# Eight short pieces for VectorE's table of the late expert tiles, in place of three blocks

## The edit

The late table's instructions stay as they are and keep their order. They are cut into eight parts, and `tile_steps` makes the parts that it is given between `turned_out(j + 2)` and `result(j - 1)`: part 0 in step 7, parts 1 and 2 in step 8, 3 and 4 in step 9, 5 and 6 in step 10, and 7 in step 11. The early table goes through the same parts, in the places it had. The diff, cut to the places where parts begin and to the callers:

```diff
@@ table(late, total, part)
                         made_one(dve.tensor_tensor(over[:], count[:].unsqueeze(2).to_broadcast([P, NE, T]), k.rep(starts, NE),
                                                    ALU.is_gt))
+                    elif part == 1:
                         all_made()
                         made_one(dve.reduce_sum(used[:], over[:], AX))
...
                         made_one(dve.tensor_tensor_scan(end[:], k.cst[:, C_ONES:C_ONES + NE], used[:], 0.0, ALU.mult, ALU.add))
-                    elif part == 1:
+                    elif part == 2:
...
                         if late:
                             made_one(dve.tensor_tensor(shifted[:], taken[:], base[:], ALU.subtract))
-                            all_made()
+                    elif part == 3:
+                        all_made()
+                        if late:
                             made_one(dve.tensor_scalar(shifted[:], shifted[:], float(P), None, ALU.mult))
...
+                    elif part == 4:
                         all_made()
                         made_one(dve.tensor_copy(k.expert_i[:, at], expert[:, at]))
                         made_one(dve.tensor_tensor(shift_step[:, 0:NE - 1], shifted[:, 1:NE], shifted[:, 0:NE - 1], ALU.subtract))
-                    else:
+                    elif part == 5:
...
+                    elif part == 6:
+                        steps, rooms = own[:, 0:n, 0:NE - 1], room_of[:, 0:n, 0:NE - 1]
                         all_made()
                         made_one(dve.reduce_sum(begin[:, at], steps, AX))
...
                             return
+                    else:
                         made_one(dve.scalar_tensor_tensor(offset[:, at], last_row[:, at], limit[:, 0:1], begin[:, at],
                                                           ALU.add, ALU.min))
...
-                            table(False, d_ot[:, 2, at:at + NE], 0)
+                            for part in range(2):
+                                table(False, d_ot[:, 2, at:at + NE], part)
                         if kt == 1 and n == NB - 1:
-                            table(False, None, 1)
-                            table(False, None, 2)
+                            for part in range(2, 7):
+                                table(False, None, part)
...
-                def tile_steps(j):
+                def tile_steps(j, *parts):
                     if j + 2 < MT:
                         turned_out(j + 2)
+                    for part in parts:
+                        table(True, ring[2][:, P + C * NE:P + C * NE + NE], part)
                     result(j - 1)
...
                 tile_steps(6)
                 placed(B - 1)
-                total = ring[2][:, P + C * NE:P + C * NE + NE]
-                table(True, total, 0)
-                tile_steps(7)
-                table(True, total, 1)
-                tile_steps(8)
-                table(True, total, 2)
-                for j in range(9, MT):
+                tile_steps(7, 0)
+                tile_steps(8, 1, 2)
+                tile_steps(9, 3, 4)
+                tile_steps(10, 5, 6)
+                tile_steps(11, 7)
+                for j in range(12, MT):
                     tile_steps(j)
                 result(MT - 1)
```

## The program it belongs to

```python
def _moe_mlp(x, gate_w, gate_b, w1, w2):
    xf = x.reshape(b * n, d)                       # 8 * 512 tokens in all, d = 128
    logits = xf @ gate_w + gate_b                  # 8 experts
    one_hot = jax.nn.one_hot(jnp.argmax(logits, axis=-1), E, dtype=xf.dtype)
    h = jax.nn.gelu(jnp.einsum('td,edh->teh', xf, w1), approximate=True)
    y = jnp.einsum('teh,ehd->ted', h, w2)
    return jnp.einsum('te,ted->td', one_hot, y).reshape(b, n, d)
...
x = x + gb * _L0_ffn_ref(h, ...)
```

## The kernel as it stood

| | |
|---|---|
| time, median of 3 runs | 689.46 us (688.08 to 689.87) |
| profiled execution, its own time | 690.73 us |
| its span | 688.9 us |
| TensorE (PE) busy | 615.9 us, 89% |
| VectorE (DVE) busy | 586.3 us, 85% |
| ScalarE (ACT) busy | 503.4 us, 73% |
| chain that ended last, by engine | PE 53%, ACT 20%, DVE 11% |

### Profiler output for the unedited kernel

The page is one execution under the profiler, slowest core; times in us unless marked ns, Lnnn a source line. Parts: engine busy times, 40 slices in busy tenths (PEclk is TensorE's granted clock), DMA queues, the critical chain, the costliest instruction groups (busy, mean ns, idle before and its releaser), DMA issues.

```text
span 688.9 us, 16395 instructions
## 1 busy us (share of the span) xinstructions
PE 615.9 (89%) x5313; PEld 308.2 (45%) x5313; DVE 586.3 (85%) x1481; ACT 503.4 (73%) x1079; POOL 414.9 (60%) x931
## 2 busy tenths in 40 slices
PE   4688789988877898899999999999999999899994
PEld 3355556665544222223233232332323322589993
DVE  6886999998877988899999999999999994776552
ACT  3653777788655378888888888888888889755661
POOL 4411567667655743436676887887877862566553
PEclk9998999999999589999999999999999999999998
DMA  6564143335354121137120301203012010456510
GB/s 182 154 236 131 38 131 125 121 126 184 115 162 139 47 92 47 47 97 240 35 61 2 116 25 48 81 13 116 24 41 89 13 47 22 141 172 182 159 34 9
DMA packets 42899, 66.25 MB, mean 96 GB/s; under 512 B 7948, under 2 KB 36335, under 8 KB 39808
## 3 DMA queue, kind: packets, MB, share of 16 engines
q1 hardware_dynamic: 39232, 56.73, 27.8%
q0 software_dynamic: 3296, 8.41, 3.4%
q10 hardware_dynamic: 288, 0.07, 0.0%
HBM read 41.64 MB, written 22.26 MB: 93 GB/s over the span
## 4 chain that ended last, share of the span: by engine, by line
PE 53%; ACT 20%; DVE 11%; issue 6%; SPq 5%; POOL 3%; DMA 2%; ACTq 0%; POOLq 0%; DVEq 0%
PE bank L1118 12%; ACT arena L2082 10%; PE pair L1107 8%; PE bank L1079 7%; PE pair L1366 4%; DVE arena L1619 3%; DVE arena L1437 2%; PE bank L1129 2%; PE pair L1375 2%; PE bank L1375 2%; ACT arena L2051 2%; PE pair L1159 2%; PE bank L960 1%; PE pair L1079 1%; POOL arena L683 1%
## 5 line engine op out<-in xcount | busy, mean ns | idle before, releaser
L2082 ACT ACTIVATE arena<-pair 128x512 f32<-128x512 f32 x506 | 278.1, 603 | 52.6 <-PE pair L1107 50.6
L1619 DVE TENSOR_REDUCE arena<-bank 128x1 f32<-128x512 f32 x388 | 251.4, 682 | 10.1 <-PE bank L1079 7.1
L1107 PE MATMUL pair<-q_stack,k_stack 64*128 64x512 bf16 x506 | 158.1, 386 | 5.9 <-ACT arena L2082 5.1
L1079 PE MATMUL bank<-k_stack,q_stack 63*128 63x512 bf16 x388 | 136.6, 396 | 8.9 <-DVE arena L1619 4.8
L1118 PE MATMUL bank<-arena,values 128*9 128x512 f32 x1024 | 134.5, 597 | 1.6 <-ACT arena L2082 1.5
L1437 DVE TENSOR_TENSOR arena<-bank,cst 128x512 f32<-128x512 f32 x128 | 82.0, 682 | 16.5 <-PE bank L946 16.1
L1619 DVE TENSOR_REDUCE arena<-pair 128x1 f32<-128x512 f32 x124 | 84.3, 680 | 2.4 <-PE pair L1079 2.0
L748 POOL TENSOR_TENSOR arena<-arena 128x32 f32<-128x32 f32 (+6 forms) x312 | 68.4, 219 | 24.4
L1079 PEld LDWEIGHTS bank<-k_stack,q_stack 63*128 63x128 bf16 x388 | 33.1, 93 | 110.1 <-ACT arena L2087 24.8
L1107 PEld LDWEIGHTS pair<-q_stack,k_stack 64*128 64x128 bf16 x506 | 40.6, 93 | 47.4 <-ACT arena L2082 21.4
L1079 PE MATMUL pair<-k_stack,q_stack 63*128 63x512 bf16 x124 | 49.0, 395 | 0.5 <-ACT arena L2103 0.3
(11 more groups left out here) (318 smaller groups left out, 1222.1 us busy)
## 6 DMA issues: line engine op xcount, KB each, us to landing
softmax_parts<-arena SPq DMA_DIRECT2D x8, 768.0 KB, 4.1
q_stack<-softmax_parts SPq DMA_DIRECT2D x48, 128.0 KB
k_stack<-softmax_parts SPq DMA_DIRECT2D x48, 128.0 KB
linear_parts<-arena SPq DMA_DIRECT2D x7, 768.0 KB, 3.7
q_stack<-linear_parts SPq DMA_DIRECT2D x42, 128.0 KB
k_stack<-linear_parts SPq DMA_DIRECT2D x42, 128.0 KB
arena<-in_L_ffn_w_dram SPq DMA_DIRECT2D x16, 256.0 KB, 4.4
v_all<-token_rows SPq DMA_DIRECT2D x20, 192.5 KB, 2.8
```

The source lines that it names most:

```text
L1079: pe.matmul(bank[:], qs[b % 2][rows, slot, qt * P:(qt + 1) * P], ks[b % 2][rows, slot, :], start=True, stop=True).then_inc(d_s_m, 1)
L1107: pe.matmul(score_bank(s)[:], ks[u][rows, 2 * g + x, kt * P:(kt + 1) * P], qs[u][rows, 2 * g + x, :], start=True, stop=True).then_inc(d_s_ ...
L1619: dve.reduce_max(mx[:, m % 2, col:col + 1], bank[:], AX).then_inc(d_s_mr, 1)
L2082: act.activation(pt[:, kt % 2, x, half, :], score_bank(s)[:], ACT.Exp, scale=SCALE).then_inc(d_s_e, 1)
```

## Measured

Change in run time: -0.25%.

The changed kernel took 687.63 us (median of 16 runs, 686.85 to 689.77) against 689.72 us for the kernel before (median of 16): the ratio is 0.9975 with a 95% interval of 0.9967 to 0.9983, or 1.7 us less (1.2 to 2.3 us); the medians differ by 2.1 us. One of the sixteen runs of the kernel before took 821.24 us and is left out of the ratio, as only fast runs are compared.

The account below looks back on a forecast made before the run. TensorE was taken to pace the expert stage once the late table is done; 3.1 us of blocked-table cost less 0.6 us of new stall gave a 2.5 us gain, all reaching the end: 687.0 us, range 686.0 to 688.8.

Parts of the forecast that it names:

- the outcome that was given 0.36: Whole kernel: measured time within 0.3% of the kernel before, chance 0.36.
- The ceiling of 3.1 us: Expert stage, three TensorE steps: 8.80 us against 5.70 us plain, so the blocked table costs at most 3.10 us.
- The stall that the pieces would leave: TensorE, expert stage: VectorE's lag beyond the free part remains as a new stall of 0.6 us.
- the way to a slower kernel: Expert stage: each piece holds TensorE for its full length, 5.78 us in place of 3.1 us, 692.1 us; slower 0.04.
- 1.17 us of lag is free: Plain expert step: turned tile ready at 626.36, next turn starts at 627.53, so 1.17 us of VectorE lag is free.
- A second term: VectorE, steps 7 to 11: about 0.80 us idle a step takes in pieces; lag grows from 0.13 to 1.79 us.
- the pieces themselves: VectorE, steps 7 to 11: pieces estimated at 0.93, 1.20, 1.10, 1.50 and 1.06 us.
- The late offsets: Late tiles: offsets come about 3 us later, at an estimated 625.3 us; tile 17's load still lands in time.

## Review

### Why the prediction had the gain nearly right and the free lag wrong

- **Main cause.** The late table in three blocks held up VectorE's scaling of the tiles that TensorE had turned, and TensorE may not turn the next tile before that is done. VectorE came to tile 11 at 622.28 us, where 1.90 us a step from the turn of tile 9 (it ended at 615.21 us) gives 619.0 us. TensorE, which paces this stage at 1.90 us a tile, stood still for it: 18.36 us for eight steps that take 15.2 us unhindered. Cut into pieces of 0.86 to 1.48 us, the table fits largely into VectorE's idle time. TensorE's eight steps from the up matmuls of tile 7 to those of tile 15 fell from 18.36 to 16.14 us, 2.22 us, and all of it reached the end, since TensorE is busy from there on. The measured time fell by 0.25% (0.17% to 0.33%).
- **What was forecast and how it came out.** Forecast was 687.0 us, a gain of 2.5 us, with the most weight (0.60) on more than 0.3% faster. It came to 687.63 us, a ratio of 0.9975, just short of that bound (its interval reaches past it), so the outcome that was given 0.36 came. The ceiling of 3.1 us, what the blocks cost TensorE, was right: three steps took 8.80 us for 5.70 us of plain steps. The stall that the pieces would leave was put at 0.6 us and was 0.89 us. That each piece would hold TensorE for its full length, the way to a slower kernel, did not happen: 5.62 us of pieces cost those 0.89 us.
- **The step that failed: "1.17 us of lag is free".** The lag is how late VectorE's scaled tile is against plain steps, and the free part is what TensorE doesn't notice. The step compared the end of VectorE's scaled tile with the start of the next turn on TensorE. But behind the wait for that tile TensorE also reads the expert's number into a register, which gives the address of the weights for the down matmuls, and it needed 1.06 to 1.10 us from the tile to the first down matmul at the two larger stalls. A plain step has 1.28 us there, so 0.22 us is free, by the shorter of the two. With the read moved ahead of the wait the three stalls went and the eight steps took 15.27 us in place of 16.14 us; with the same move and the blocks kept, they took 17.62 us in place of 18.36 us. With the short pieces kept, four extra pieces of VectorE work in plain steps cost TensorE 1.99 us with the read behind the wait and 0.52 us with it ahead.
- **A second term was off the other way.** The lag was to grow by what each piece exceeds VectorE's idle time of a plain step, 0.80 us (0.39 and 0.41 us). When VectorE is behind, its own work packs into 0.92 us a step (from 622.28 to 623.20 us in the kernel before), so 0.98 us is free. The lag therefore grew to about 0.4 us at tile 11 and 0.8 us at tiles 13 and 14, where the forecast had it rise step by step to 1.79 us; the pieces themselves were sized about right, 5.62 us for an estimated 5.79 us. The two misses nearly cancel, and that the forecast came so near is luck: with 1.79 us of lag and 0.22 us of it free the stall would have been some 1.6 us, and with the lag that came and 1.17 us free it would have been none. Of the 0.89 us that came, 0.61 us is idle time ahead of down matmuls, and the rest is their slower restart, which the forecast left out (1.15 us in place of 1.06 us, three times).
- **The late offsets cost nothing, as forecast.** The cast that gives them ran at 623.41 us, the load of tile 17 was issued at 624.35 us, and TensorE turned that tile at 630.14 us; such a load lands in 2.7 us, at most 4.1 us. The load does wait for them now, 1.7 us, where before it waited for the stores of the rows alone.

### What to carry to other kernels

To find how late a producer may be, follow the consumer's program past the wait: what stands behind it in the same queue, a register read above all, is added to each late arrival, though the profile shows it only as "issue" ahead of a later instruction, or under the name of an engine that had long been done. A short piece of work hides when it is smaller than the idle time of a backlogged step plus that free lag (here 0.98 + 0.22 = 1.2 us): extra work of 0.87 us in a plain step cost TensorE nothing, and 1.34 us cost it 0.18 us. Of the table's pieces those of 1.48 and 1.39 us made VectorE late. Where a register's value is known early, read it ahead of the wait: in the changed kernel that took another 0.87 us off the eight steps and 0.73 us off the six ahead of them.

### What the runs showed of the hardware

A register read on TensorE's queue is short by its record (39 reads of the changed kernel: 296 to 561 ns, median 303 ns) and long in its effect: with the register operation of 151 ns and the check of 18 ns behind it, some 0.6 us pass, and from the awaited tile to the start of the matmuls 1.06 us. With the read ahead of the wait, in the kernel with the three blocks, a turned tile was followed by down matmuls 0.39 us later (621.32 to 621.71 us).

The Trainium skill, page "Perfetto Trace Analysis", section "Sequencer-only Instruction (DRAIN, etc)", says that a sequencer's wait and its update afterwards are left out of the record, and that the next instruction is fetched only once the update has been pushed. The trace fits this as far as its start times, given to 0.1 us, can show: the read and the register operation take 0.467 us by their records (316 and 151 ns), and 0.6 us pass from the start of the read at 619.2 us to that of the check at 619.8 us.

The same skill, page "DMA: Bandwidth & Descriptors", section "Latency and other measured facts", gives a floor of about 600 ns for `tensor_load`. Here the median record is half of that, 303 ns, and the read with the two instructions behind it comes to about 0.6 us; for this read the measured record decides.
